# Attention row sums on VectorE instead of ScalarE's accumulated output

## The chip, the cores and the metric

The kernel runs on one core of a Trainium2 chip, as one program. The metric is the device time of that core in microseconds (us). The core's engines work side by side, each through its own list of instructions in order: TensorE (PE, with its weight loads as PEld), VectorE (DVE), ScalarE (ACT), GpSimd (POOL) and SyncE (SP), which here only issues transfers. They wait for one another on semaphores.

## What is computed

A one-layer model over 64 sequences of 128 tokens: hashed embeddings and a projection, attention with 8 heads, and a feed-forward part with emulated integer quantisation. The part that is touched is the softmax of the attention:

```python
dots = jnp.einsum('bhid,bhjd->bhij', q, k) * SCALE
bias = conv[:, dist]
attn = jax.nn.softmax(dots + bias[None], axis=-1)
out = jnp.einsum('bhij,bhjd->bhid', attn, v)
...
return out @ W_out + b_out
```

For each sequence and head there are 128 rows of 128 logits. Softmax needs each row's maximum, the exponentials and the sum of the row's exponentials.

## The kernel before

**Stages.** `prepare` folds weights; `attention` works through the 64 sequences; `feed_forward` follows when all of them are done (its input scale is a maximum over all tokens). Attention takes from about 60 to 480 us of the span.

**Pipeline over sequences.** Attention is written as slots. Slot n of an engine is its list of work at the moment when sequence n enters; each engine also works on sequences n-1, n-2 and n-3 there. Four sequences make a group, and s = n mod 4 is the place in it. Groups of four share front work (normalising, turning, projecting to keys and values), which is dealt out over the slots: VectorE's at s = 0 and s = 3, and reductions over finished rows at s = 1 and s = 2. Groups 2 to 11 run in a hardware loop of two groups per pass; the rest is written out. The order on each engine is fixed by the code; semaphores alone decide when an instruction starts.

**One sequence's way**, with the line numbers of the kernel before:
- TensorE writes the scores `ps_scores` (L595).
- VectorE adds the position bias and moves them to `lg` (L910), then takes the negated row maxima of the 8 heads in one reduction of 128 x 1024 (L920, `row_max`). The semaphore `maxed` releases ScalarE.
- ScalarE, one slot later, does 8 exponentials of 128 x 128 in place in `lg` (L742), one for each head, each with `accum_out` into `sums`. Each shows as two records, ACTIVATE and ACTIVATION_READ_ACCUMULATOR. The last one signals `exped`.
- TensorE turns the exponentials into `ps_probs` (L613) on `exped`, ScalarE copies them to `pT` (L754).
- VectorE, after `row_max` of the next sequence and front work, waits for `exped`, takes the reciprocal of the 128 x 8 sums (L933) and spreads it to `inv_wide` (L936), which signals `widened`.
- TensorE, one slot later, multiplies with the values (L631, "mix", which waits for `widened`) and turns `inv_wide` beside it (L634). ScalarE copies that to `inv_T` (L748), which comes after its exponentials of the next sequence. VectorE multiplies the two into `oT` (L917), TensorE projects `oT` to `ps_y` (L621), and VectorE adds that to the residual (L904).

**What stands in a row in one slot.** VectorE: L904, L910, a statistic (L913), L917, L920, front work, then L933 and L936. ScalarE: 8 exponentials, `inv_T`, a front copy, `pT`, and up to two more front copies, which TensorE's last front matmuls of the slot release. TensorE: scores, mix, front, turns of the exponentials, front, projection, front.

Of the kernel before, what the change touches and what calls it, by code (L numbers as in the profile page):

```python
# [5 lines left out]
ALU = mybir.AluOpType  # L6
ACT = mybir.ActivationFunctionType
F32 = mybir.dt.float32
# [5 lines left out]
AX_X = mybir.AxisListType.X  # L14
RMAX = bass.bass_isa.ReduceOp.max

P = 128
# [8 lines left out]
H = 8  # L26
# [333 lines left out]
def transposed(t, i, j, hl):  # L360

    w = (t["wup"], t["wgate"], t["wdown"])[i][:, hl, :, :].rearrange("p t n -> p (t n)")
    return w[:, j * 512:(j + 1) * 512]


def is_seq(n):

    return not isinstance(n, int) or 0 <= n < NSEQ


def wait(eng, sem, value):

    if not isinstance(value, int) or value > 0:
        eng.wait_ge(sem, value)


def attention(nc, t, a, emb, h2, h2_d, h2_saved):
# [5 lines left out]
    with ExitStack() as ctx:  # L383
        def sb(name, shape, dt):
            return ctx.enter_context(nc.sbuf_tensor(name, shape, dt))

        def sem(name):
            return ctx.enter_context(nc.semaphore(name))
# [15 lines left out]
        lg = sb("lg", [P, 2, H, P], F32)  # L404
        row_max = sb("row_max", [P, 2, H], F32)
        pT = sb("pT", [P, 2, H, P], F32)
        sums = sb("sums", [P, 2, H], F32)
        inv_sum = sb("inv_sum", [P, H], F32)
        inv_wide = sb("inv_wide", [P, 2, H * DV], F32)
        inv_T = sb("inv_T", [P, DT * P], F32)  # L410
# [25 lines left out]
        mixed = sem("mixed")  # L436
        inverted = sem("inverted")
        widened = sem("widened")
        inv_copied = sem("inv_copied")
        o_normed = sem("o_normed")  # L440
        projected = sem("projected")
# [35 lines left out]
        def before(g, k):  # L477

            if not isinstance(g, int):
                return g * UNITS + (len(units_of(-2)) + len(units_of(-1)) + k)  # L480
            return sum(len(units_of(e)) for e in range(-2, g)) + units_of(g).index(k)
# [16 lines left out]
        @block.sync  # L498
        def _(sp):
            flat_h2 = h2.rearrange("p n f -> p (n f)")  # L500
            with sp.Fori(0, NG) as g:
                part = bass.ts(g, GS * DM)
                sp.wait_ge(h2_done, g * GS + GS)
                sp.dma_start(h2_d[:, part], flat_h2[:, part]).then_inc(h2_saved, 16)
# [173 lines left out]
        @block.scalar  # L678
        def _(act):
            def unit(g, k):  # L680
                act.wait_ge(front_done, before(g, k) + 1)

            def copy_raw(G):
                unit(G - 2, RAW)
                act.copy(eT_hl[:, :], ps_f[:, RAW % 2, 0:GT // 2].bitcast(F16)).then_inc(front_read, 1)

            def copy_h(G, k):
                if k == H0:

                    wait(act, residual, G)  # L690
                    wait(act, stats1, G * 2)
                unit(G - 2, k)
                act.mul(h_res[:, 2 * (k - H0):2 * (k - H0) + 2, :], ps_f[:, k % 2, :].rearrange("p (s f) -> p s f", f=DM),
                        a["h_scale"][:, 0:1]).then_inc(front_read, 1)

            def copy_normal_split(G):
                unit(G - 1, NORMAL_SPLIT)
                act.copy(xT_hl[:, :], ps_f[:, NORMAL_SPLIT % 2, 0:GT // 2].bitcast(F16)).then_inc(front_read, 1)

            def copy_normal_whole(G, par):  # L700
                unit(G - 1, NORMAL_WHOLE)

                wait(act, scores, (G - 1) * GS)
                act.mul(xT[:, par, :], ps_f[:, NORMAL_WHOLE % 2, :], 1.0 / SC_X).then_inc(front_read, 1)

            def copy_keys(G, par, pair):
                k = Q0 + pair
                unit(G - 1, k)
                act.mul(kT[:, par, pair, :], ps_f[:, k % 2, :], 1.0 / (SC_X * SC_G)).then_inc(front_read, 1)  # L709

            def copy_values(G, par, k):
                if k == V0:

                    wait(act, mixed, (G - 1) * GS)
                unit(G, k)
                act.mul(v[:, par, 2 * k:2 * k + 2, :, :].rearrange("p s h d -> p (s h d)"), ps_f[:, k % 2, :],
                        1.0 / (SC_X * SC_V)).then_inc(front_read, 1)

            def front_units(g, s, par):

                nxt, raw = is_seq((g + 1) * GS), is_seq((g + 2) * GS)
                if s == 0 and is_seq(g * GS):
                    return [None, lambda: copy_values(g, par, V0), lambda: copy_values(g, par, V1)]
                if s == 1 and nxt:
                    return [lambda: copy_normal_split(g + 1), lambda: copy_normal_whole(g + 1, 1 - par)] + (
                        [lambda: copy_raw(g + 2)] if raw else [])
                if s == 2 and nxt:
                    return ([lambda: copy_h(g + 2, H0), lambda: copy_h(g + 2, H1)] if raw else [None]) + [
                        lambda: copy_keys(g + 1, 1 - par, 0)]
                if s == 3 and nxt:  # L730
                    return [lambda: copy_keys(g + 1, 1 - par, 1), lambda: copy_keys(g + 1, 1 - par, 2),
                            lambda: copy_keys(g + 1, 1 - par, 3)]
                return []

            def slot(g, s, par):
                n = g * GS + s
                front = front_units(g, s, par)
                if is_seq(n - 1):
                    b = (s + 1) % 2
                    act.wait_ge(maxed, n)  # L740
                    for q in range(H):
                        last = act.activation(lg[:, b, q, :], lg[:, b, q, :], ACT.Exp, bias=row_max[:, b, q:q + 1],  # L742
                                              accum_out=sums[:, b, q:q + 1])
                    last.then_inc(exped, 1)
                if is_seq(n - 2):
                    act.wait_ge(mixed, n - 1)
                    wait(act, o_normed, n - 2)
                    act.copy(inv_T[:, :], ps_o[:, DT * P:2 * DT * P]).then_inc(inv_copied, 1)  # L748
                if front and front[0]:
                    front[0]()  # L750
                if is_seq(n - 1):
                    act.wait_ge(p_turned, n)
                    wait(act, mixed, n - 2)
                    act.copy(pT[:, b, :, :].rearrange("p (u q) j -> p u (q j)", u=2), ps_p[:, :, :]).then_inc(p_copied, 1)  # L754
                for unit_read in front[1:]:
                    unit_read()

            def front0():
                copy_raw(0)
                high_weights(0)  # L760
                high_weights(1)
                copy_h(0, H0)
                copy_h(0, H1)
                high_weights(2)
                copy_normal_split(0)
                copy_normal_whole(0, 0)
                for pair in range(HP):
                    copy_keys(0, 0, pair)
                copy_raw(1)
                for n in range(3, 6):  # L770
                    high_weights(n)
                copy_h(1, H0)
                copy_h(1, H1)
                for n in range(6, 9):
                    high_weights(n)

            def high_weights(n):

                act.wait_ge(ffw_turned, n + 1)
                act.activation(transposed(t, n // 3, n % 3, 0), ps_p[:, n % 2, :], ACT.Copy, scale=SC_W).then_inc(ffw_high, 1)  # L780

            grouped(act, front0, slot)

        @block.gpsimd
# [68 lines left out]
        def _(dve):  # L853
# [42 lines left out]
            def slot(g, s, par):  # L896
                n = g * GS + s
                b = s % 2
# [31 lines left out]
                    dve.wait_ge(stats2, n - 2)  # L930
                if is_seq(n - 1):
                    dve.wait_ge(exped, n)
                    dve.reciprocal(inv_sum[:, :].rearrange("p (a u) -> p a u", u=2),  # L933
                                   sums[:, 1 - b, :].rearrange("p (u a) -> p a u", u=2)).then_inc(inverted, 1)
                    dve.wait_ge(inverted, n)
                    dve.tensor_copy(inv_wide[:, 1 - b, :].rearrange("p (h d) -> p h d", d=DV),  # L936
                                    inv_sum[:, :].unsqueeze(2).to_broadcast([P, H, DV])).then_inc(widened, 1)
# [41 lines left out]
            def low_weights(n):  # L979
# [3 lines left out]
                                         transposed(t, n // 3, n % 3, 0), ALU.mult, ALU.subtract).then_inc(ffw_low, 1)  # L983

            grouped(dve, front0, slot)


# [655 lines left out]
```

## Time and profile before

| | |
|---|---|
| median of 3 runs | 1040.15 us (1038.36 to 1040.33) |
| the profiled execution, its own time | 1042.52 us |
| its span | 1040.7 us |
| granted TensorE clock over the span | 0.971 |
| busy over the span | PE 83%, DVE 81%, ACT 69%, POOL 19% |
| 200 to 300 us (attention): busy of 100 us | ACT 89.51, DVE 83.53, PE 77.75 |
| 490 us to the end (feed-forward): busy of 551 us | PE 510.37, DVE 455.00, ACT 338.24 |

The shares over the whole span mix two stages with different limits. Between 100 and 400 us attention repeats with a period of four sequences, so a stretch of one period, read instruction by instruction, stands for most of the stage. In such a timeline a row's bracket gives the time that its engine was idle ahead of it and which instruction ended that.

### The profile page before, as it was taken

Reading aid. Unit: us, or ns where it says so; the run is one execution under the profiler, and the core shown is the slowest. Engines: PE = TensorE matmul, PEld = TensorE weight load, DVE = VectorE, ACT = ScalarE, POOL = GpSimd, SP = SyncE. Lnnn points to the kernel's source line nnn. Section 1 sums busy time; section 2 is a strip of 40 time slices with the busy share of each in tenths; the row PEclk is TensorE's granted clock in tenths of the full one; section 3 lists DMA queues with packets and bytes.
Section 4 is the critical chain, followed back from the end, with each engine's and each line's share of the span. In section 5 each row is a group of like instructions: output and inputs, shape, how many; then the busy total and the mean of one; then the engine's idle time right before and its main releaser. Section 6 shows DMA issues by size and latency. Waiting matters only on the chain.

```text
span 1040.7 us, 18380 instructions
## 1 busy us (share of the span) xinstructions
PE 867.2 (83%) x5732; PEld 510.9 (49%) x5732; DVE 837.9 (81%) x1282; ACT 722.9 (69%) x1579; POOL 201.8 (19%) x221
## 2 busy tenths in 40 slices
PE   4477777777777777773999999999979999499998
PEld 4344444444444444442344444444424444288887
DVE  4767888888888888875477768899988999978885
ACT  1368888888888888882233338888879999634332
POOL 4433333333333331100000002333310000000000
PEclk9989999999999999996899999999989999799999
DMA  7000000000000000000476778888856666747762
GB/s 231 9 6 26 26 27 25 25 25 25 25 25 25 25 26 22 21 21 27 139 256 218 249 251 281 265 283 278 286 170 191 195 200 199 278 160 238 248 216 76
DMA packets 62117, 138.43 MB, mean 133 GB/s; under 512 B 22208, under 2 KB 33792, under 8 KB 61952
## 3 DMA queue, kind: packets, MB, share of 16 engines
q1 hardware_dynamic: 59600, 135.64, 38.3%
q0 software_dynamic: 2048, 2.10, 1.0%
q8 instruction: 20, 0.33, 0.1%
q10 hardware_dynamic: 432, 0.22, 0.1%
q14 instruction: 17, 0.14, 0.0%
HBM read 65.59 MB, written 68.16 MB: 129 GB/s over the span
## 4 chain that ended last, share of the span: by engine, by line
PE 32%; DMA 7%; ACT 4%; DVE 4%; issue 3%; POOL 2%; SPq 1%; DVEq 0%; POOLq 0%; ACTq 0%
PE ps_c L1617 19%; PE ps_c L1263 12%; DMA work<-gate_scratch 6%; POOL work L1357 2%; ACT work L1316 1%; ACT work L1319 1%; DVE big L1395 1%; ACT wgate_hl L1322 1%; DMA work<-level_scratch 1%; SPq L1176 1%; DVE big L1420 0%; DVE xq_hl L1464 0%; DMA work<-work 0%; DMA level_scratch<-work 0%; DVE wgate_hl L1402 0%
## 5 line engine op out<-in xcount | busy, mean ns | idle before, releaser
L1617 PE MATMUL ps_c<-xq_hl,wup_hl 128*128 (+1 forms) x1152 | 255.4, 382 | 11.8 <-DVE amax L1390 6.0
L742 ACT ACTIVATE lg<-lg,row_max 128x128 f32<-128x128 f32 x512 | 197.4, 390 | 0.1
L1617 PEld LDWEIGHTS ps_c<-xq_hl,wup_hl 128*128 128x128 f16 x1152 | 111.6, 98 | 154.6 <-DVE amax L1390 11.9
L1263 PE MATMUL ps_c<-wdown_hl,work 128*128 128x256 f16 x1152 | 127.5, 274 | 7.5 <-DVE work L1471 7.5
L613 PE MATMUL ps_probs<-ident,lg 128*128 128x128 f32 x512 | 71.9, 285 | 73.2 <-ACT lg L742 73.1
L1617 PE MATMUL ps_c<-xq_hl,wgate_hl 128*128 (+1 forms) x576 | 127.0, 384 | 7.0 <-DVE xq_hl L1375 7.0
L1263 PEld LDWEIGHTS ps_c<-wdown_hl,work 128*128 128x128 f16 x1152 | 113.4, 98 | 21.6 <-issue 7.8
L1285 ACT COPY big<-ps_c 128x1536 f32<-128x1536 f32 x32 | 46.1, 1440 | 100.3 <-PE ps_c L1617 97.9
L1329 ACT CAST work<-xq_hl 128x1536 f16<-128x1536 int16 x32 | 47.1, 1472 | 81.8 <-DVE xq_hl L1464 81.8
L613 PEld LDWEIGHTS ps_probs<-ident,lg 128*128 128x128 f32 x512 | 56.4, 143 | 91.8 <-ACT lg L742 91.8
L742 ACT ACTIVATION_READ_ACCUMULATOR lg<-lg,row_max 128x1 f32 x512 | 97.3, 190 | 0.0
L910 DVE TENSOR_TENSOR lg<-ps_scores,pos_bias 128x1024 f32<-128x1024 f32 x64 | 78.4, 1225 | 22.1 <-PE ps_scores L595 14.5
L1617 PEld LDWEIGHTS ps_c<-xq_hl,wgate_hl 128*128 128x128 f16 x576 | 56.9, 99 | 76.9 <-DVE xq_hl L1375 7.3
L1357 POOL TENSOR_SCALAR work<-work 128x1536 uint16<-128x1536 f32 x32 | 47.1, 1473 | 233.8 <-ACT work L1295 149.3
L754 ACT COPY pT<-ps_probs 128x1024 f32<-128x1024 f32 x64 | 64.8, 1013 | 38.8 <-PE ps_probs L613 38.8
L595 PE MATMUL ps_scores<-kT,xT 64*128 64x512 f32 x256 | 74.0, 655 | 12.5 <-ACT kT L709 11.1
L920 DVE TENSOR_REDUCE row_max<-lg 128x8 f32<-128x1024 f32 x64 | 77.4, 1209 | 0.1
L1383 DVE TENSOR_REDUCE amax<-big 128x1536 f32 (+1 forms) x32 | 56.0, 1750 | 16.0 <-ACT big L1285 15.7
L621 PE MATMUL ps_y<-wo,oT 128*128 128x256 f32 x256 | 67.7, 388 | 0.9 <-DVE oT L917 0.9
L917 DVE TENSOR_TENSOR oT<-ps_o,inv_T 128x256 f32<-128x256 f32 x64 | 27.2, 425 | 48.8 <-ACT inv_T L748 48.8
L1295 ACT ACTIVATE work<-big,s_gate 128x1536 f32 (+1 forms) x32 | 50.4, 1576 | 16.6 <-POOL work L1357 13.7
L1402 DVE CUSTOM_DVE_ANT_0 wgate_hl<-wgate_hl,work,acc_p 128x1536 int16<-128x1536 int16 x31 | 56.4, 1819 | 6.2 <-POOL work L1357 5.9
(189 smaller groups left out, 1472.8 us busy)
## 6 DMA issues: line engine op xcount, KB each, us to landing
gate_scratch<-big SPq DMA_DIRECT2D x32, 768.0 KB, 3.3
work<-gate_scratch SPq DMA_DIRECT2D x32, 768.0 KB, 4.5
level_scratch<-work SPq DMA_DIRECT2D x32, 384.0 KB, 2.5
work<-level_scratch SPq DMA_DIRECT2D x32, 384.0 KB, 3.4
qu_scratch<-work SPq DMA_DIRECT2D x32, 384.0 KB, 2.6
xq_hl<-qu_scratch SPq DMA_DIRECT2D x16, 768.0 KB, 5.6
h_scratch<-big SPq DMA_DIRECT2D x16, 512.0 KB, 2.6
xq_hl<-h_scratch SPq DMA_DIRECT2D x16, 512.0 KB, 6.4
```

Of the source, the lines that this page charges most:

```text
L595: last = pe.matmul(ps_s[:, parity, :], xT[r, par, s * P:(s + 1) * P], kT[r, par, :, s * P:(s + 1) * P], start=True, stop=True)
L613: last = pe.transpose(ps_p[:, q // HP, q % HP * P:(q % HP + 1) * P], lg[:, b, q, :], t["ident32"][:, :])
L621: last = pe.matmul(ps_y[:, 0:DM], oT[:, s % 2, k * P:(k + 1) * P], a["wo"][:, k, :], start=k == 0, stop=k == DT - 1)
L742: last = act.activation(lg[:, b, q, :], lg[:, b, q, :], ACT.Exp, bias=row_max[:, b, q:q + 1], accum_out=sums[:, b, q:q + 1])
L754: act.copy(pT[:, b, :, :].rearrange("p (u q) j -> p u (q j)", u=2), ps_p[:, :, :]).then_inc(p_copied, 1)
L910: dve.tensor_tensor(lg[:, b, :, :].rearrange("p (u q) j -> p u (q j)", u=2), ps_s[:, :, :], a["bias"][:, :, :, :].rearrange("p u q j -> p ...
L920: dve.tensor_reduce(row_max[:, b, :], lg[:, b, :, :], AX_X, ALU.max, negate=True).then_inc(maxed, 1)
L1263: last = pe.matmul(ps_c[b % 2][:, s // 2, s % 2 * DM:(s % 2 + 1) * DM], o_hl[:, b % 2, xh, k * GT + s * P:k * GT + (s + 1) * P], t["wdown" ...
L1357: pool.tensor_scalar(lv[:, ch, :], sig, 65536.0, 1.0, ALU.mult, ALU.mult).then_inc(levelled, 1)
L1383: dve.tensor_reduce(amax[:, bass.ts(m, 1)], staged[:, b * NCH + ch, :], AX_X, ALU.max, apply_absolute_value=True).then_inc(g_maxed, 1)
L1402: dve.tensor_tensor_reduce(mag[:, ch, :], mag[:, ch, :], lv[:, ch, :], 1.0, 0.0 if first(m) else acc_p[:, 1 - ch:2 - ch], ALU.mult, ALU.ma ...
L1617: last = pe.matmul(ps[:, f, :], w[:, wh, k, cols], xq[:, xh, k, tok], start=i == 0, stop=i == len(terms) - 1)
```

## The change

ScalarE's exponentials no longer have the accumulated output. VectorE, after its wait for `exped`, sums the 8 x 128 exponentials of each row from `lg` in one reduction of 128 x 1024 into `sums`, signals a new semaphore `summed`, waits for it, and goes on with the reciprocal. `sums` loses its second buffer, since one engine now writes and reads it. Nothing else is touched.

```diff
-        sums = sb("sums", [P, 2, H], F32)
+        sums = sb("sums", [P, H], F32)
...
+        summed = sem("summed")
...
-                        last = act.activation(lg[:, b, q, :], lg[:, b, q, :], ACT.Exp, bias=row_max[:, b, q:q + 1],
-                                              accum_out=sums[:, b, q:q + 1])
+                        last = act.activation(lg[:, b, q, :], lg[:, b, q, :], ACT.Exp, bias=row_max[:, b, q:q + 1])
...
                     dve.wait_ge(exped, n)
+                    dve.tensor_reduce(sums[:, :], lg[:, 1 - b, :, :], AX_X, ALU.add).then_inc(summed, 1)
+                    dve.wait_ge(summed, n)
                     dve.reciprocal(inv_sum[:, :].rearrange("p (a u) -> p a u", u=2),
-                                   sums[:, 1 - b, :].rearrange("p (u a) -> p a u", u=2)).then_inc(inverted, 1)
+                                   sums[:, :].rearrange("p (u a) -> p a u", u=2)).then_inc(inverted, 1)
```

VectorE in the loop, from the middle of a slot s = 0 (the last front work, on `e_hl`) into slot s = 1, before:

```order
L862 SCALAR_TENSOR_TENSOR e_hl<-emb_rows,e_hl 128x4x64 [waits e_split]
L933 RECIPROCAL inv_sum<-sums 128x8 [waits exped,stats2]
L936 COPY inv_wide<-inv_sum 128x256 [waits inverted]
L941 BN_AGGR mv<-bn 128x2
L904 ISA [waits projected]
```

The same place after:

```order
L862 SCALAR_TENSOR_TENSOR e_hl<-emb_rows,e_hl 128x4x64 [waits e_split]
L933 TENSOR_REDUCE sums<-lg 128x8 [waits exped,stats2]
L935 RECIPROCAL inv_sum<-sums 128x8 [waits summed]
L938 COPY inv_wide<-inv_sum 128x256 [waits inverted]
L943 BN_AGGR mv<-bn 128x2
```

The wait for `exped` has moved to the new reduction, and the reciprocal carries the wait for `summed` itself.

ScalarE at s = 1 of the written-out part (`xT_hl`, `xT` and `eT_hl` are front copies), before:

```order
L742 ACTIVATE lg,sums<-lg,row_max 128x128 [waits maxed]
L742 ACTIVATE lg,sums<-lg,row_max 128x128 x7
L748 COPY inv_T<-ps_o 128x256 [waits o_normed,mixed]
L698 COPY xT_hl<-ps_front 128x512 [waits front_done]
L754 COPY pT<-ps_probs 128x1024 [waits mixed,p_turned]
```

The same place after:

```order
L743 ACTIVATE lg<-lg,row_max 128x128 [waits maxed]
L743 ACTIVATE lg<-lg,row_max 128x128 x7
L748 COPY inv_T<-ps_o 128x256 [waits o_normed,mixed]
L699 COPY xT_hl<-ps_front 128x512 [waits front_done]
L754 COPY pT<-ps_probs 128x1024 [waits mixed,p_turned]
```

The order is the same; `sums` is gone from what the exponentials write. TensorE's and POOL's lists are unchanged but for line numbers.

## Rows read from the trace of the kernel before

**Rows 1.** Busy time by stretch: stretch, length, busy us (instructions) by engine, PEclk, DMA

```profile
200.00:300.00 100.00, 77.75 (x663) 48.88 (x660) 83.53 (x186) 89.51 (x321) 33.99 (x41) 1.00 0.07 25
```

**Rows 2.** Groups, 60 to 480 us: line, instruction, shapes, count | busy us, mean ns | idle before

```profile
L742 ACT ACTIVATE lg<-lg,row_max 128x128 f32<-128x128 f32 x512 | 197.4, 390 | 0.1
L742 ACT ACTIVATION_READ_ACCUMULATOR lg<-lg,row_max 128x1 f32 x512 | 97.3, 190 | 0.0
...
L709 ACT ACTIVATE kT<-ps_front 128x512 f32<-128x512 f32 x60 | 35.8, 597 | 5.4 <-PE ps_front L558 3.5
L748 ACT COPY inv_T<-ps_o 128x256 f32<-128x256 f32 x64 | 22.6, 353 | 2.1 <-PE ps_o L634 2.1
...
L920 DVE TENSOR_REDUCE row_max<-lg 128x8 f32<-128x1024 f32 x64 | 77.4, 1209 | 0.1
L917 DVE TENSOR_TENSOR oT<-ps_o,inv_T 128x256 f32<-128x256 f32 x64 | 27.2, 425 | 48.8 <-ACT inv_T L748 48.8
```

**Rows 3.** Timeline of VectorE, s = 0 to s = 1: start us, us, instruction [idle before]

```profile
243.23 1.21 DVE L920 TENSOR_REDUCE row_max<-lg 128x8 f32<-128x1024 f32 x1
...
246.41 0.20 DVE L933 RECIPROCAL inv_sum<-sums 128x8 f32<-128x8 f32 x1
246.64 0.29 DVE L936 COPY inv_wide<-inv_sum 128x256 f32<-128x256 f32 x1
...
247.52 1.23 DVE L910 TENSOR_TENSOR lg<-ps_scores,pos_bias 128x1024 f32<-128x1024 f32 x1 [0.19 <-DVE big L904]
...
249.48 0.42 DVE L917 TENSOR_TENSOR oT<-ps_o,inv_T 128x256 f32<-128x256 f32 x1 [0.40 <-ACT inv_T L748]
249.82 1.21 DVE L920 TENSOR_REDUCE row_max<-lg 128x8 f32<-128x1024 f32 x1
```

**Rows 4.** Timeline of VectorE, the three slots before, s = 1 to s = 0

```profile
223.69 1.21 DVE L920 TENSOR_REDUCE row_max<-lg 128x8 f32<-128x1024 f32 x1
...
229.72 0.42 DVE L917 TENSOR_TENSOR oT<-ps_o,inv_T 128x256 f32<-128x256 f32 x1 [1.04 <-ACT inv_T L748]
230.06 1.21 DVE L920 TENSOR_REDUCE row_max<-lg 128x8 f32<-128x1024 f32 x1
...
236.31 0.42 DVE L917 TENSOR_TENSOR oT<-ps_o,inv_T 128x256 f32<-128x256 f32 x1 [0.87 <-ACT inv_T L748]
236.65 1.21 DVE L920 TENSOR_REDUCE row_max<-lg 128x8 f32<-128x1024 f32 x1
...
240.92 1.23 DVE L910 TENSOR_TENSOR lg<-ps_scores,pos_bias 128x1024 f32<-128x1024 f32 x1 [0.33 <-PE ps_scores L595]
...
242.89 0.42 DVE L917 TENSOR_TENSOR oT<-ps_o,inv_T 128x256 f32<-128x256 f32 x1 [0.41 <-ACT inv_T L748]
```

**Rows 5.** Timeline of VectorE near the start of attention

```profile
70.90 1.23 DVE L910 TENSOR_TENSOR lg<-ps_scores,pos_bias 128x1024 f32<-128x1024 f32 x1 [3.61 <-PE ps_scores L595]
```

**Rows 6.** Timeline of TensorE at the same place as rows 3, and in slot s = 3

```profile
236.07 1.09 PE L613 MATMUL ps_probs<-ident,lg 128*128 128x128 f32 x8 [1.33 <-ACT lg L742]
...
244.02 1.03 PE L621 MATMUL ps_y<-wo,oT 128*128 128x256 f32 x4
244.88 0.60 PE L566 MATMUL ps_front<-mv_hl,xT_hl 128*128 128x256 f16 x4
245.41 1.13 PE L595 MATMUL ps_scores<-kT,xT 64*128 64x512 f32 x4
247.08 0.64 PE L631 MATMUL ps_o<-pT,v 128*32 128x128 f32 x16 [0.53 <-DVE inv_wide L936]
247.65 0.44 PE L634 MATMUL ps_o<-ident,inv_wide 128*128 128x128 f32 x2
```

**Rows 7.** Timeline of TensorE near the end of attention

```profile
457.23 1.88 PE L613 MATMUL ps_probs<-ident,lg 128*128 128x128 f32 x8 [1.75 <-ACT lg L742]
...
473.85 1.45 PE L613 MATMUL ps_probs<-ident,lg 128*128 128x128 f32 x8 [1.89 <-ACT lg L742]
```

**Rows 8.** Busy time by stretch, columns as in rows 1

```profile
458.00:459.00 1.00, 1.00 (x7) 1.00 (x6) 1.00 (x2) 0.00 (x0) 0.00 (x0) 0.50 0.00 0
```

## The prediction

> **What bounds the kernel now.** I read the busy time by stretch first. In the middle of attention ScalarE is busy 89.5% and VectorE 83.5% of the time, TensorE 78% at the full granted clock of 1.00 [rows 1]. So two engines are close to full, and the change takes from the one and gives to the other. Feed-forward is not touched; it starts when attention ends, so what attention gains or loses moves the end one for one.
>
> Next come the groups. The 512 exponentials take 197.4 us and the reads of their accumulators 97.3 us [rows 2]. VectorE waits 48.8 us ahead of `oT` (L917), always for ScalarE's `inv_T`, which stands behind the exponentials on ScalarE [rows 2]. So ScalarE, with the turn on TensorE that it waits for, sets the pace and VectorE has idle time. How much is read from the timeline, over one period of four slots, from `row_max` at 223.69 to `row_max` at 249.82: 26.13 us [rows 3, 4]. Its idle time that another engine ends is 1.04 + 0.87 + 0.41 + 0.40 ahead of `oT` and 0.14 ahead of the bias add at 240.92 (0.33 less the 0.19 that the wait for its own residual add costs in the other slots, as at 247.52): 2.86 us [rows 3, 4]. The rest, 23.27 us, is VectorE's own work.
>
> **The change: VectorE.** Four reductions of 128 x 1024 come into each period. The nearest row is `row_max`, the same form over the same tile, 1.21 us [rows 2]. The reciprocal then waits for the sum; of such a pair the trace has reciprocal and spread, where the second starts 0.03 after the first has ended (246.41 + 0.20, then 246.64) [rows 3]. So one sum costs 1.21 + 0.03 = 1.24 us on VectorE. Bounds: 1.12 if the wait cost nothing, as `row_max` after `oT` starts 0.08 before its end (249.48 + 0.42 against 249.82) [rows 3], and 1.40 if the wait cost 0.19 like the one after the residual add [rows 3]. I take 1.24, since the wait is carried by the reciprocal itself as it is in the row.
>
> What the trace shows, then, is a wait that costs some 0.1 us against no wait. The Trainium skill, "VectorE: DVE Perf Modes", section "The DRAIN you can't avoid", says of a semaphore after each operation that it "costs nothing extra". By that page the sum would be nearer to 1.12 and the whole some 6 us lower; I follow the row.
>
> **The change: ScalarE.** The reads go. An exponential with its read takes 0.39 of start-to-start time (197.4 + 97.3 us are 294.7, but they overlap; eight of them take about 3.1). Without the read it is between 0.29 (overlapping by 0.1, as neighbouring copies do) and 0.39, so between 0 and 0.7 us for each sequence. None of it counts in the sum, if VectorE is the bound and ScalarE in time. Whether it is: take R as the start of `row_max`. `oT` ends at R + 0.08, the projection and the last front matmuls on TensorE take 0.86 + 0.60 by the starts in rows 6, ScalarE's front copy 0.60 [rows 2], so its exponentials start at about R + 2.1. They end between R + 4.6 and R + 5.3, and `inv_T` with 0.35 [rows 2] is there by R + 4.9 to 5.7. VectorE wants it for the next `oT` in the shortest slot, s = 1 to s = 2, at 229.72 - 223.69 - 1.04 + 1.24 = R + 6.2 [rows 4]. So there is 0.5 to 1.3 us of cover at the tightest place, and the waits ahead of `oT` go. If that cover were gone, all of the 2.86 us would stay and a period would cost 4 x 1.24 = 4.96 more.
>
> **The sum.** A period becomes 23.27 + 4.96 = 28.23 us, 2.10 longer than 26.13. Attention has 16 groups. In the middle 12 that makes 12 x 2.10 = 25.2 us. In the first two and the last two it is less: VectorE has longer waits there, as the 3.61 us at 70.90 [rows 5], lacks part of its front work, and the chain of exponentials, turn and copy that it waits for gets shorter by up to 0.7. Each such slot lies between -0.7 and +1.24; by the slots with and without front work I take +2 for the four groups, from -5 to +8. Together 27 us.
>
> **TensorE's clock.** The delayed `inv_wide` opens a gap on TensorE. At s = 0 the projection follows `oT`; with the starts of rows 6 (0.86, 0.53, then 1.13 for the scores) TensorE is through with the next scores at R + 2.65. The mix then waits for `widened`: before, 246.64 + 0.29 - 243.23 = R + 3.70, now R + 4.94, and the matmul starts 0.15 later as at 247.08 [rows 3, 6]. The gap of 0.53 becomes 2.4 us, once in a period. What the trace shows of such gaps: after 1.33 us of idling the turn of the exponentials runs at its usual 1.09 [rows 6]; after 1.75 it takes 1.88 and the granted clock stands at 0.50, which is 1.2 instead of 2.4 GHz; after 1.89 it takes 1.45 [rows 7, 8]. So I expect the lower level after a good part of these gaps. Its price: mix and turn of `inv_wide` take 247.65 + 0.44 - 247.08 = 1.01 [rows 6]; at 1.88 / 1.09 = 1.72 times that they end 0.73 later, and `inv_T` comes at R + 7.2 where VectorE wants it at 249.48 - 243.23 - 0.40 + 1.24 = R + 7.1 [rows 3]. That is 0.15 us. If the low clock lasts through the turn and the projection of that slot too, TensorE is some 3.2 us late there (0.7 to 0.9 for each of mix, turn and projection, and 0.2 to 0.5 for each of three front units); less the cover of 1.3 that leaves 1.7 us of waiting in the slot behind. Over 14 periods with that gap the clock costs between 0 and 24 us. I take 0.3 us each, 4 us, since the short case has its cover and the long one needs all of the slot at the low level.
>
> Against the profiled execution: 1042.52 + 27 + 4 = 1073.5 us. That execution lies 2.4 us above the median of the runs, so the forecast in terms of the median is 1040.15 + 31, **1071 us**.
>
> **Rivals.**
> - *The clock stays low through whole slots.* 14 x 1.7 = 24 in place of 4: 1091 us. For it: the gap is longer than all those after which the clock stood low. Against: while TensorE waits at s = 3 as well, a slower TensorE fills its own gaps, and the next one gets shorter.
> - *VectorE's sum is cheap, and the change pays or costs nothing.* It decides at the point where four sums fit into the idle 2.86 us: 0.71 us each, a bit over half of `row_max`. At 0.6 a period would be 23.27 + 2.4 = 25.7, 0.4 shorter, and with the shorter exponentials at the ends the time would be some 1032 us. Only a sum that runs at twice the rate of a maximum could do that; for it speaks that the spread of 256 elements takes 0.29 where `oT` with 256 takes 0.42 [rows 3], so not all forms go at one rate. Against it speaks `row_max`, the same form.
> - *The waits stay.* If ScalarE does not get ahead (a front copy that comes later than I think), the sums come on top: 64 x 1.24 = 79, 1119 us. Against: the cover of 0.5 us holds even with exponentials as long as before.
> - *The change does less than it says.* Without a shorter exponential the time would be the same as in my forecast, as it isn't on the path.
> - *The semaphore costs nothing, and more is hidden at the ends.* 48 x 0.12 = 6 less, 5 less at the ends, no clock cost: 1056 to 1066 us.
>
> **How the numbers follow.** About 0.2% (2 us) is what a measurement of this kernel can tell from no change. VectorE as the bound with little clock cost, 1066 to 1076: 0.52. Low clock through whole slots, 1076 to 1095: 0.28. A cheaper wait and more hidden, 1056 to 1066: 0.10. The waits stay, beyond 1095: 0.04. Faster by a cheap sum: 0.04, and 0.02 for a tie. The range from 1060 to 1092 leaves out about 0.15 to 0.2. Faster 0.04, same 0.02, slower 0.94.
>
> **What would show it.** Right: between 100 and 400 us VectorE near 100% busy but for its own 0.19 waits, the idle time ahead of `oT` almost gone, `sums` at 1.2 us x 64, a period of 28.2 us, ScalarE falling below 80% with waits ahead of its exponentials for `row_max`. On TensorE, gaps of about 2.4 us ahead of the mix at s = 1 and, where the clock falls, turns near 1.9 us. Wrong: sums far from 1.2 us, waits of over 0.3 us a slot ahead of `oT` while the clock is at 1.00, a period below 27.5 or above 29.5, or a feed-forward that changes its length.

## The result and the profile after

The changed kernel takes 1067.64 us (median of 4 executions, 1064.83 to 1069.92) against 1039.93 for the kernel before: 1.0268 times as long, 95% interval 1.0239 to 1.0297. The forecast was 1071, with 1060 to 1092 as its range. The profiled execution is the shortest of the four, 1064.83 us with a span of 1063.0, against 1042.52 and 1040.7 before.

First the busy time by stretch in the middle of attention (columns as in [rows 1]):

```profile
200.00:300.00 100.00, 78.68 (x628) 50.68 (x629) 94.19 (x183) 73.31 (x182) 33.12 (x39) 0.95 0.08 26
```

VectorE has gone from 83.5 to 94.2% and ScalarE from 89.5 to 73.3%. The bound has changed engines. The groups between 60 and 510 us show the same (columns as in [rows 2]):

```profile
L910 DVE TENSOR_TENSOR lg<-ps_scores,pos_bias 128x1024 f32<-128x1024 f32 x64 | 78.3, 1224 | 11.2 <-DVE big L904 8.4 <-PE ps_scores L596 2.2
L933 DVE TENSOR_REDUCE sums<-lg 128x8 f32<-128x1024 f32 x64 | 77.6, 1212 | 2.4 <-DVE bn L868 2.3
L920 DVE TENSOR_REDUCE row_max<-lg 128x8 f32<-128x1024 f32 x64 | 77.4, 1209 | 0.1
...
L917 DVE TENSOR_TENSOR oT<-ps_o,inv_T 128x256 f32<-128x256 f32 x64 | 26.3, 411 | 5.8 <-ACT inv_T L748 4.9
...
L886 DVE TENSOR_TENSOR x_dup<-emb_rows,rs 128x512 f32<-128x512 f32 x15 | 15.4, 1029 | 0.0
```

The new sum takes what `row_max` takes. The wait ahead of `oT`, 48.8 us before [rows 2], is 5.8. What is left ahead of L910 is mostly VectorE's wait for itself (8.4 of 11.2 us). One row was not foreseen: `x_dup` has a mean of 1029 ns.

ScalarE's exponentials keep their 390 ns, but without the reads they overlap, and the engine now idles ahead of `inv_T`:

```profile
L743 ACT ACTIVATE lg<-lg,row_max 128x128 f32<-128x128 f32 x512 | 155.9, 390 | 3.3 <-DVE row_max L920 3.1
...
L748 ACT COPY inv_T<-ps_o 128x256 f32<-128x256 f32 x64 | 23.2, 363 | 47.0 <-PE ps_o L635 47.0
```

VectorE's timeline from s = 0 to s = 1, the place of [rows 3]:

```profile
252.02 1.21 DVE L920 TENSOR_REDUCE row_max<-lg 128x8 f32<-128x1024 f32 x1
253.14 1.05 DVE L886 TENSOR_TENSOR x_dup<-emb_rows,rs 128x512 f32<-128x512 f32 x1
...
255.56 1.21 DVE L933 TENSOR_REDUCE sums<-lg 128x8 f32<-128x1024 f32 x1
256.81 0.20 DVE L935 RECIPROCAL inv_sum<-sums 128x8 f32<-128x8 f32 x1
257.04 0.29 DVE L938 COPY inv_wide<-inv_sum 128x256 f32<-128x256 f32 x1
...
257.93 1.22 DVE L910 TENSOR_TENSOR lg<-ps_scores,pos_bias 128x1024 f32<-128x1024 f32 x1 [0.19 <-DVE big L904]
259.07 0.42 DVE L913 BATCH_NORM_STATS2 bn<-big 128x6 f32 x1
259.40 0.41 DVE L917 TENSOR_TENSOR oT<-ps_o,inv_T 128x256 f32<-128x256 f32 x1
259.72 1.21 DVE L920 TENSOR_REDUCE row_max<-lg 128x8 f32<-128x1024 f32 x1
```

The reciprocal starts 1.25 us after the sum, and no bracket stands ahead of `oT`. The slot takes 7.70 us (6.59 before).

TensorE at the same place and in an earlier group:

```profile
200.95 1.05 PE L632 MATMUL ps_o<-pT,v 128*32 128x128 f32 x16 [2.70 <-DVE inv_wide L938]
...
202.84 1.83 PE L614 MATMUL ps_probs<-ident,lg 128*128 128x128 f32 x8
...
257.48 0.64 PE L632 MATMUL ps_o<-pT,v 128*32 128x128 f32 x16 [2.70 <-DVE inv_wide L938]
...
258.55 1.04 PE L614 MATMUL ps_probs<-ident,lg 128*128 128x128 f32 x8
```

The gap of 0.53 us [rows 6] is now 2.70. After some of these gaps the mix and the turn run at the low clock (1.05 and 1.83 us, with a granted clock of 0.54 from 200.9 to 204.6), after others at the full one (0.64 and 1.04, granted 1.00 from 257.4 to 259.5).

Where the time went, by the starts of `row_max`: from the first to that of group 2, 48.9 us in place of 51.5. From group 2 to group 14, the 12 middle groups, 338.25 in place of 313.56, so +24.7:

```profile
110.48 1.21 DVE L920 TENSOR_REDUCE row_max<-lg 128x8 f32<-128x1024 f32 x1
...
448.73 1.21 DVE L920 TENSOR_REDUCE row_max<-lg 128x8 f32<-128x1024 f32 x1
```

From there to the last `row_max` +1.0. What comes ahead of the first adds 0.5, and what comes after the last (the tail of attention and feed-forward) takes 1.3 off. Together +22.3, the difference of the spans.

### The profile page after: what moved, and what is told of

It is laid out like the page before. It is cut to its first block, busy times and chain, and to the rows that moved or that the text cites. A ratio compares the mean times of both kernels' runs of the same rounds, so it can differ in the third digit from the quotient of the medians.

```text
span 1063.0 us, 17932 instructions
## 1 busy us (share of the span) xinstructions
PE 888.4 (84%) x5732; PEld 525.2 (49%) x5732; DVE 915.0 (86%) x1346; ACT 680.3 (64%) x1067; POOL 201.3 (19%) x221
## 4 chain that ended last, share of the span: by engine, by line
PE 31%; DMA 7%; ACT 4%; DVE 4%; issue 3%; POOL 2%; SPq 1%; DVEq 0%; POOLq 0%; ACTq 0%
PE ps_c L1619 19%; PE ps_c L1265 12%; DMA work<-gate_scratch 5%; POOL work L1359 2%; ACT work L1318 1%; ACT work L1321 1%; DVE big L1397 1%; ACT wgate_hl L1324 1%; DMA work<-level_scratch 1%; SPq L1178 1%; DVE big L1422 0%; DVE xq_hl L1466 0%; DMA work<-work 0%; DMA level_scratch<-work 0%; DVE wgate_hl L1404 0%
## 5 line engine op out<-in xcount | busy, mean ns | idle before, releaser
L743 ACT ACTIVATE lg<-lg,row_max 128x128 f32<-128x128 f32 x512 | 155.9, 390 | 3.3 <-DVE row_max L920 3.1
L632 PE MATMUL ps_o<-pT,v 128*32 128x128 f32 x1024 | 44.7, 295 | 58.5 <-DVE inv_wide L938 58.5
L614 PE MATMUL ps_probs<-ident,lg 128*128 128x128 f32 x512 | 76.5, 298 | 14.4 <-ACT lg L743 14.2
L910 DVE TENSOR_TENSOR lg<-ps_scores,pos_bias 128x1024 f32<-128x1024 f32 x64 | 78.3, 1224 | 11.2 <-DVE big L904 8.4
L622 PE MATMUL ps_y<-wo,oT 128*128 128x256 f32 x256 | 71.8, 404 | 15.1 <-DVE oT L917 15.0
L632 PEld LDWEIGHTS ps_o<-pT,v 128*32 128x32 f32 x1024 | 27.3, 115 | 108.2 <-issue 92.5
L933 DVE TENSOR_REDUCE sums<-lg 128x8 f32<-128x1024 f32 x64 | 77.6, 1212 | 2.4 <-DVE bn L868 2.3
L614 PEld LDWEIGHTS ps_probs<-ident,lg 128*128 128x128 f32 x512 | 63.4, 155 | 26.7 <-ACT lg L743 26.6
```

The source lines that it names most:

```text
L614: last = pe.transpose(ps_p[:, q // HP, q % HP * P:(q % HP + 1) * P], lg[:, b, q, :], t["ident32"][:, :])
L622: last = pe.matmul(ps_y[:, 0:DM], oT[:, s % 2, k * P:(k + 1) * P], a["wo"][:, k, :], start=k == 0, stop=k == DT - 1)
L632: pe.matmul(ps_o[c * DV:(c + 1) * DV, k * P:(k + 1) * P], v[:, vpar, vs, HP * k + c, :], pT[:, b, c % 2 * HP + 2 * k + c // 2, :], start=T ...
L910: dve.tensor_tensor(lg[:, b, :, :].rearrange("p (u q) j -> p u (q j)", u=2), ps_s[:, :, :], a["bias"][:, :, :, :].rearrange("p u q j -> p ...
L933: dve.tensor_reduce(sums[:, :], lg[:, 1 - b, :, :], AX_X, ALU.add).then_inc(summed, 1)
```

## The experiments

Each is the changed kernel with the edit shown, unless it says otherwise; times are medians, ratios stand against the kernel before on the same chip.

**The change again.**

> The changed kernel once more, to have it beside the other three on one chip. Theory (VectorE's own work decides; the clock costs little): 1065 to 1070 us, a period of 28.0 to 28.5 us between 100 and 400 us, idle time of VectorE ahead of oT below 0.1 us a slot. Rival (the extra time over 1064 is TensorE's low clock): executions with a lower mean clock are the longer ones, by as much as 5 us, and VectorE waits for inv_T in them.

1066.11 us, ratio 1.0252 (1.0217 to 1.0286). The 12 middle groups take 338.42 us, 28.2 each, as in the first profile. The executions range from 1065.24 to 1068.9 at mean clocks between 0.946 and 0.957; the mean clock does not order them, so the rival in its simple form falls. One slot shows the clock all the same. The first two groups take 52.4 us here and 48.9 in the first profile. In both, TensorE has a gap of about 2.85 us near 87 us; behind it the turn runs at the full clock in the first profile (granted 1.00 from 89.8 to 93.0), and at the low clock here (0.50 from 89.6 to 95.6):

```profile
90.80 1.04 PE L614 MATMUL ps_probs<-ident,lg 128*128 128x128 f32 x8
```

```profile
91.46 1.91 PE L614 MATMUL ps_probs<-ident,lg 128*128 128x128 f32 x8
```

VectorE's next slot, here:

```profile
95.86 0.42 DVE L904 TENSOR_TENSOR big<-ps_y,big 128x256 f32<-128x256 f32 x1 [0.84 <-PE ps_y L622]
97.20 1.23 DVE L910 TENSOR_TENSOR lg<-ps_scores,pos_bias 128x1024 f32<-128x1024 f32 x1 [0.92 <-PE ps_scores L596]
99.29 0.42 DVE L917 TENSOR_TENSOR oT<-ps_o,inv_T 128x256 f32<-128x256 f32 x1 [0.53 <-ACT inv_T L748]
```

That slot takes 7.61 us in place of 5.15. So the low clock cost 2.5 us there, most of what the two profiles differ by in these groups.

**No sum at all.**

```diff
-                    dve.tensor_reduce(sums[:, :], lg[:, 1 - b, :, :], AX_X, ALU.add).then_inc(summed, 1)
-                    dve.wait_ge(summed, n)
...
             def front0():
+                dve.memset(sums[:, :], 1.0).then_inc(summed, 1)
+                dve.wait_ge(summed, 1)
                 split_raw(0, 0)
```

> ScalarE's half of the change alone: no accumulated output and no sum on VectorE either; the sums are a constant 1, so the rows of the softmax are not normalised. Theory: ScalarE with the turn set the pace before, so its 0.75 us for each sequence come off: a period of 26.13 - 3.0 = 23.1, near VectorE's own 23.0, and 995 to 1003 us. Rival (the reads of the accumulators were hidden and ScalarE was not the bound): within 3 us of 1040.

993.8 us, ratio 0.9551 (0.9522 to 0.9579). The groups of VectorE there:

```profile
L910 DVE TENSOR_TENSOR lg<-ps_scores,pos_bias 128x1024 f32<-128x1024 f32 x64 | 78.4, 1224 | 19.7 <-PE ps_scores L596 11.2 <-DVE big L904 8.0
...
L917 DVE TENSOR_TENSOR oT<-ps_o,inv_T 128x256 f32<-128x256 f32 x64 | 26.4, 413 | 7.2 <-ACT inv_T L748 6.8
```

The middle groups take 279.57 us, 23.3 each, where VectorE's own work was worked out as 23.27. That the two are so near is partly chance: VectorE still waits 11.2 us for scores there, and `x_dup` has grown to 0.89 us. The reads of the accumulators were on the path before: without them, and with nothing in their place, 46 us go, and the wait ahead of `oT` falls from 48.8 to 7.2 us.

**Half of each row.**

```diff
-                    dve.tensor_reduce(sums[:, :], lg[:, 1 - b, :, :], AX_X, ALU.add).then_inc(summed, 1)
+                    dve.tensor_reduce(sums[:, :], lg[:, 1 - b, :, 0:P // 2], AX_X, ALU.add).then_inc(summed, 1)
```

> The change with a sum over half of each row (64 of 128 exponentials), so the sums are wrong by the other half. A sum then takes 1.21 - 64 x 8 / 0.96 ns = about 0.68 us, with its wait 0.71, which is the point from which the prediction said the change would cost nothing. Theory: period 22.95 + 4 x 0.71 = 25.8, 0.3 below the kernel before, and 1028 to 1038 us. Rival (what costs is the further instruction with its wait, or the gap on TensorE, not its length): above 1048 us.

1038.75 us, ratio 0.998 (0.9959 to 1.0002).

```profile
L933 DVE TENSOR_REDUCE sums<-lg 128x8 f32<-128x512 f32 x64 | 43.4, 678 | 2.4 <-DVE bn L868 2.2
```

It is the length of the sum on VectorE that costs: 64 sums shorter by 0.53 us are 34 us, and 27 us go. With 0.68 us for the sum (0.71 with the wait, where the prediction put the turning point) the kernel as a whole is even with the one before, but not for the reason given. The middle groups take 317.55 us, 4.0 more than before, 26.5 each rather than the expected 25.8: `oT` still waits 4.8 us in them, and `x_dup` takes 4.2 us more than before, as in the change. The stretches ahead of and behind the middle groups make up for it; the first two groups take 47.6 us in place of 51.5. In the middle of attention the turning point therefore lies below 0.71.

**The sum without its wait.**

```diff
-                    dve.tensor_reduce(sums[:, :], lg[:, 1 - b, :, :], AX_X, ALU.add).then_inc(summed, 1)
+                    dve.tensor_reduce(sums[:, 1 - b, :], lg[:, 1 - b, :, :], AX_X, ALU.add).then_inc(summed, 1)
...
-                                   sums[:, :].rearrange("p (u a) -> p a u", u=2)).then_inc(inverted, 1)
+                                   sums[:, b, :].rearrange("p (u a) -> p a u", u=2)).then_inc(inverted, 1)
```

(`sums` with two buffers, set to 1 at first, which counts once on `summed`.)

> The change with two buffers of sums, where the reciprocal takes the sums of the sequence before, so that it never waits for the reduction just ahead of it; each sequence is normalised by the sums of another. Theory (a waited-for reduction costs 0.03 behind its end, an unwaited one lets the next start 0.1 before it): 0.12 to 0.13 us less for each sequence, 7 to 8 us less than the change, 1058 to 1061 us. Rival (a semaphore behind an operation costs nothing extra): 1065 to 1069 us, like the change.

1056.19 us, ratio 1.0135 (1.0102 to 1.0169), some 10 us below the change.

```profile
258.91 1.21 DVE L933 TENSOR_REDUCE sums<-lg 128x8 f32<-128x1024 f32 x1
260.04 0.20 DVE L935 RECIPROCAL inv_sum<-sums 128x8 f32<-128x8 f32 x1
```

1.13 from start to start in place of 1.25: the wait for an operation just ahead costs 0.12 us, 64 times about 8 us. The Trainium skill ("VectorE: DVE Perf Modes", section "The DRAIN you can't avoid") says that eight chained copies took the same time with a semaphore after each as with one after the last alone. This trace does not agree with that for a sum and the reciprocal that waits for it (1.25 against 1.13 us), and the measurement decides.

**Both sums.** The exponentials keep an accumulated output, into a tile that nobody reads.

```diff
-                        last = act.activation(lg[:, b, q, :], lg[:, b, q, :], ACT.Exp, bias=row_max[:, b, q:q + 1])
+                        last = act.activation(lg[:, b, q, :], lg[:, b, q, :], ACT.Exp, bias=row_max[:, b, q:q + 1],
+                                              accum_out=acc_sums[:, b, q:q + 1])
```

> VectorE's half alone: the exponentials keep an accumulated output (into a tile that nobody reads) and VectorE sums as well. Theory: ScalarE is in time either way, so 1066 to 1071 us, within 4 us of the change. Rival (it is the relief of ScalarE that holds the change at +28): up to 1040 + 64 x 1.24 = 1119 us.

1075.1 us, ratio 1.0321 (1.0285 to 1.0357): 9 us slower than the change beside it (1066.11), more than the theory allowed and far less than the rival. The middle groups take 341.96 us, 3.5 more than in the change. Of these groups, five take 6.3 to 6.4 us for the slot s = 1 to s = 2, as in the change, three 6.85 and four 7.4. One of the long ones, on VectorE, TensorE and ScalarE:

```profile
237.95 1.21 DVE L922 TENSOR_REDUCE row_max<-lg 128x8 f32<-128x1024 f32 x1
245.02 0.42 DVE L919 TENSOR_TENSOR oT<-ps_o,inv_T 128x256 f32<-128x256 f32 x1 [0.90 <-ACT inv_T L750]
```

```profile
235.71 0.64 PE L633 MATMUL ps_o<-pT,v 128*32 128x128 f32 x16 [2.58 <-DVE inv_wide L940]
...
236.78 1.60 PE L615 MATMUL ps_probs<-ident,lg 128*128 128x128 f32 x8
...
239.03 1.77 PE L623 MATMUL ps_y<-wo,oT 128*128 128x256 f32 x4
```

```profile
241.06 0.59 ACT L687 COPY eT_hl<-ps_front 128x512 f16<-128x512 f16 x1 [1.14 <-PE ps_front L521]
244.63 0.35 ACT L750 COPY inv_T<-ps_o 128x256 f32<-128x256 f32 x1
```

After the gap the turn and the projection run at the low clock, ScalarE gets its last front copy 1.14 us late, its exponentials (3.1 us with the reads) end late, and VectorE waits 0.90 ahead of `oT`. So ScalarE's relief does matter, as cover against a slow TensorE.

That is 3.5 us; the rest of the difference lies outside the middle groups. In the first and last groups ScalarE's chain sets the pace, and there the reads come back:

```profile
74.01 0.42 DVE L919 TENSOR_TENSOR oT<-ps_o,inv_T 128x256 f32<-128x256 f32 x1 [1.77 <-ACT inv_T L750]
```

The second slot takes 7.75 us (7.74 before, 6.02 in the second profile of the change), the third 6.59 (6.58 and 5.84), and two slots near the end 6.12 and 6.59 (5.42 and 5.72 in the change): 4.0 us together.

**The gap filled.**

```diff
+                    if s == 1 and is_seq(n):
+                        for _ in range(16):
+                            pe.matmul(ps_o[:, 0:P], t["ident32"][:, :], t["ident32"][:, :], start=True, stop=True)
                     pe.wait_ge(widened, n - 1)
```

> The change with 16 idle matmuls of 128 x 128 on TensorE at s = 1, ahead of the wait for widened, which fill the gap of 2.7 us; their product is overwritten. Theory (the low clock after the gap costs 0.3 us of waiting ahead of oT in some of the groups): the granted clock stays at 1.00 between 100 and 400 us, 1 to 4 us less than the change, 1062 to 1066 us. Rival (the clock takes no time at all): no difference, 1066 to 1068 us. Second rival (the low clock is behind most of the 28 us): below 1055 us.

1077.63 us, ratio 1.033 (1.0292 to 1.0369). The filler was sized wrong:

```profile
259.51 3.84 PE L607 MATMUL ps_o<-ident 128*128 128x128 f32 x32
263.28 0.64 PE L635 MATMUL ps_o<-pT,v 128*32 128x128 f32 x16
```

The 16 products are 32 matmuls and run beyond `widened`, so the mix comes late and the time says nothing about the clock.

> The variant with both sums (accumulated output kept, and VectorE's reduction; 1075.1 us) with the same 16 idle matmuls at s = 1. Theory (it is slower than the change because TensorE's low clock after the gap eats the cover that the longer exponentials leave): back to 1064 to 1068 us, and the waits of 0.9 us ahead of oT at s = 2 are gone. Rival (it is slower because the longer exponentials sit on the path at the full clock): 1072 to 1077 us.

The same filler in the variant with both sums: 1082.34 us, ratio 1.0404 (1.0364 to 1.0444). The time expected for it fell too, for the same reason. The other half of its expectation came true: the waits of 0.9 us ahead of `oT` at s = 2 are gone, and the slots from s = 1 to s = 2 in the middle groups are all between 6.26 and 6.42 us. So with TensorE at the full clock the reads cost nothing there. In groups 2 to 10 without low clock the periods of both filled versions lie between 28.73 and 28.86 us, with and without the reads on ScalarE, and the middle groups as a whole differ by 0.4 us; the first two groups differ by 3.4.

**The gap filled in part** (8 products).

> The change with 8 idle products at s = 1 in place of 16; the 16 took 3.84 us and ran 1.1 us beyond the gap, which is what made that variant 10 us slower. 8 should take 1.9 us and end 0.7 us ahead of widened. Theory (the low clock costs the change a few waits ahead of oT): clock 1.00 between 100 and 400 us, the slots from s = 1 to s = 2 all at 6.4 us, 1062 to 1066 us. Rival (it costs nothing): 1066 to 1068 us. Second rival (idle matmuls cost as much as the low clock): above 1069 us.

1062.24 us, ratio 1.0228 (1.0192 to 1.0264). The granted clock is 0.98 between 100 and 400 us: it still falls once in some four periods, at another place (turns of 1.91 us at 163.3, 276.0 and 388.6). The middle groups take 335.94 us, 2.3 less than in the change, and the slots from s = 1 to s = 2 there are all between 6.26 and 6.42. The intervals of this variant and of the change overlap, so the gain in time (some 4 to 5 us by the medians) is likely, not certain; that the waits after low-clock slots went is in the trace.

**POOL's addition moved.** In the change, `x_dup` takes 1.05 us, and POOL's addition of the output bias overlaps it:

```profile
251.28 2.36 POOL L815 TENSOR_TENSOR big<-h_res,bout_row 128x1024 f32 x1
```

It ends at 253.64, 0.50 after `x_dup` has started. Before the change it ended 0.1 us ahead of `x_dup`, since VectorE then had its waits in between.

```diff
-                if s == 0 and is_seq(n + GS):
-                    add_bias(g + 1)
...
                     if s == 1:
                         copy_row_numbers(g + 3, 1 - par)
+                        add_bias(g + 1)
                         gather(1 - par, 0)
                         gather(1 - par, 1)
```

(with the same at s = 1 for the last groups, which don't gather.)

> The change with POOL's addition of the output bias to the residual (L815) moved from the start of slot s = 0 to slot s = 1, behind VectorE's x_dup. Theory (x_dup takes 1.05 in place of 0.68 us since POOL's addition, which also reads and writes SBUF, now overlaps it by 0.5 us): x_dup falls back to 0.68, 14 x 0.37 = 5 us less than the change, 1060 to 1063 us. Rival (x_dup is slow for another reason, such as the sum that was put next to it): x_dup stays near 1.05 and the time at 1065 to 1068 us.

1083.12 us, ratio 1.0396 (1.0362 to 1.043): 16 us worse. `x_dup` is back at 0.68, but the addition met something else:

```profile
265.93 2.34 POOL L815 TENSOR_TENSOR big<-h_res,bout_row 128x1024 f32 x1 [0.36 <-POOL row_numbers L804]
```

```profile
266.92 1.50 DVE L939 COPY inv_wide<-inv_sum 128x256 f32<-128x256 f32 x1
```

The spread takes 1.50 in place of 0.29 us, ending just behind the addition (268.42 against 268.27).

> The change with POOL's addition of the output bias (L815) behind the first two gathers of slot s = 1, so that it meets neither x_dup nor the spread of the reciprocals (which took 1.50 in place of 0.29 us, 13 times, in the first attempt at moving it). Theory (what POOL's addition runs beside decides): x_dup at 0.68 and every inv_wide at 0.29 us, 4 to 6 us less than the change, 1060 to 1063 us. Rival (the addition costs VectorE the same wherever it stands): 1065 us or more, with another instruction of VectorE longer than in the change.

With the addition behind both gathers: 1062.65 us, ratio 1.0226 (1.0187 to 1.0266).

```profile
L939 DVE COPY inv_wide<-inv_sum 128x256 f32<-128x256 f32 x64 | 20.0, 313 | 2.2
...
L887 DVE TENSOR_TENSOR x_dup<-emb_rows,rs 128x512 f32<-128x512 f32 x15 | 11.2, 746 | 0.0
```

`x_dup` has lost 4.2 of its 15.4 us, the spread gained about one, and the median is 3.5 to 5 us below the change (intervals overlap). Three of the 15 still meet the addition. Where POOL's addition runs decides which operation of VectorE grows.

**Sums on TensorE.** A version made from the kernel before, without accumulated outputs:

```diff
-                for k in range(DT):
-                    last = pe.transpose(ps_o[:, (DT + k) * P:(DT + k + 1) * P],
-                                        inv_wide[:, b, k * P:(k + 1) * P], t["ident32"][:, :])
+                for k in range(DT):
+                    for c in range(HP):
+                        last = pe.matmul(ps_o[c * DV:(c + 1) * DV, (DT + k) * P:(DT + k + 1) * P], ones_w[:, :],
+                                         pT[:, b, c % 2 * HP + 2 * k + c // 2, :], start=True, stop=True)
...
-                    dve.wait_ge(inv_copied, n - 1)
+                    dve.wait_ge(mixed, n - 1)
+                    dve.reciprocal(inv_T[:, :], ps_o[:, DT * P:2 * DT * P]).then_inc(inv_copied, 1)
+                    dve.wait_ge(inv_copied, n - 1)
```

> A version meant to beat both: no accumulated output and no sum on VectorE; TensorE multiplies a matrix of ones with the turned exponentials, 8 further matmuls in the mix in place of the two turns of inv_wide, so the sums lie in PSUM in the layout of oT, and VectorE takes their reciprocal from there just ahead of the product. ScalarE's copy inv_T goes too. Theory (the pace is set by the fuller of VectorE's own 23 us a period and ScalarE's chain, both near 23): period 22.8 to 23.6, 985 to 1002 us, like the variant without any sums (993.8 us). Rival (a reciprocal of 128 x 256 is slow, or the wait for the mix now stands on VectorE's way): above 1010 us.

1085.25 us, ratio 1.0427 (1.0401 to 1.0453). One row says why:

```profile
L914 DVE RECIPROCAL inv_T<-ps_o 128x256 f32<-128x256 f32 x63 | 110.5, 1753 | 6.1 <-PE ps_o L633 0.2
```

A reciprocal of 128 x 256 takes 1.75 us, on the engine that is the bound; 8 for each row instead of 256 took 0.20.

**Two heads on VectorE**, six by the accumulated output, from the kernel before:

```diff
+                        kept = {} if q < 2 else {"accum_out": sums[:, b, q:q + 1]}
-                        last = act.activation(lg[:, b, q, :], lg[:, b, q, :], ACT.Exp, bias=row_max[:, b, q:q + 1],
-                                              accum_out=sums[:, b, q:q + 1])
+                        last = act.activation(lg[:, b, q, :], lg[:, b, q, :], ACT.Exp, bias=row_max[:, b, q:q + 1], **kept)
...
                     dve.wait_ge(exped, n)
+                    dve.tensor_reduce(sums[:, 1 - b, 0:2], lg[:, 1 - b, 0:2, :], AX_X, ALU.add).then_inc(summed, 1)
+                    dve.wait_ge(summed, n)
```

> Two of the eight heads are summed on VectorE, six by ScalarE's accumulated output. Theory (VectorE gets 0.41 + 0.03 us for each sequence, ScalarE loses 2 x 0.095): VectorE's own work 22.95 + 4 x 0.44 = 24.7, ScalarE's chain 26.13 - 0.76 = 25.4, so a period of 25.4 and 1026 to 1034 us, faster than both. Rival (a sum on VectorE costs at any size, by its wait or the gap that it opens): 1040 us or more.

1027.64 us, ratio 0.9882 (0.9857 to 0.9907): 1.2% less than before, and less than the change.

```profile
200.00:300.00 100.00, 79.43 (x677) 50.35 (x675) 92.74 (x207) 89.71 (x299) 37.33 (x44) 1.00 0.07 23
```

```profile
L918 DVE TENSOR_TENSOR oT<-ps_o,inv_T 128x256 f32<-128x256 f32 x64 | 26.7, 418 | 15.0 <-ACT inv_T L749 14.6
...
L934 DVE TENSOR_REDUCE sums<-lg 128x2 f32<-128x256 f32 x64 | 26.3, 412 | 2.4 <-DVE bn L869 2.3
```

The middle groups take 304.71 us, 25.4 each, as forecast. Both engines are near 90%, and the clock stays at 1.00.

## Why the prediction was right, and where a step missed

- **The bound changes from ScalarE to VectorE: shown.** Without any sum a period is 23.3 us, with half a sum 26.5, with the whole sum 28.2 (forecast 28.23), against 26.13 before.
- **Price of a sum, 1.24: right.** 1.21 + 0.04 in the trace, and the run without the wait gives its 0.12.
- **The middle groups: 25.2 us for the sums and 3.6 for the clock (12 x 0.3), 28.8 in all; measured 24.7, which holds the clock's part too.** That 24.7 is so near to 25.2 is luck: several misses cancel. From start to start, the 48 sums take 59.9 us there (forecast 59.5). VectorE's own work shrinks more than the brackets told: they count idle time from the end of the row ahead, while an instruction that needn't wait starts 0.08 before that end (`oT` 0.33 us after the statistic at 259.07, which lasts 0.42). Four vanished waits gave 0.3 us a period more. The one period that was read also stood for groups in which `oT` had waited longer: 34.9 us in all 12 before, not 12 x 2.72 = 32.6. Against it stands `x_dup`, longer by about 0.35 us a period (4.2 us) for POOL's addition: taking VectorE's waits out let it arrive while the addition still ran. The prediction had not looked at what runs on POOL beside VectorE.
- **The first and last groups, +2 (from -5 to +8): measured** -2.6 at the start and +1.0 at the end in the first profile, +0.9 and +0.6 in the second.
- **The gap on TensorE and the clock, 4 us: the mechanism is right, the size somewhat high for the middle groups.** The gap was forecast at 2.4 and is 2.7 (`x_dup` again). The clock falls after many of these gaps. In the middle groups `oT` waits 1.4 us in all in the first profile and 1.7 in the second, at most 0.46 at once; with the gap filled in part they are shorter by 2.3 us, against 3.6 forecast. The long case, a whole slot at the low level, is seen in the first two groups, at 2.5 us for the slot behind. Its working has a slip: 3.2 less the cover of 1.3 is 1.9 and not 1.7, so that rival stood for 27 us and 1094, not for 24 and 1091.
- **The step that failed is in the rivals: "Without a shorter exponential the time would be the same as in my forecast, as it isn't on the path".** With the reads kept it is 1075.1 us, 9 more than the change beside it. Two things were missed. In the middle groups I had priced the cover (0.5 us at the tightest place) at the full clock and the low clock against the larger cover of 1.3, and not the two together: a low-clock slot eats more than 0.5, and 3.5 us come of it. In the first and last groups ScalarE is still on the path, as the prediction's own sum says of them (a chain shorter by up to 0.7), and the reads cost some 4 us there.
- **Total.** +31 was forecast, of which 27 for the sums and 4 for the clock. The medians give +27.7 and, in the second set, +25.8. The two profiles of the change have the middle groups within 0.2 us of each other; their first two groups differ by 3.5 us, 2.5 of it the slot behind one low-clock stretch. The difference between the other executions was not traced.

## What to carry to other kernels

Moving work off a full engine pays only up to the idle time of the engine that gets it, in the same stretch; here that was worked out as 0.71 us a sequence for a reduction of 1.21, and in the middle groups it was less, since a sum of that length still made them 4.0 us longer. Of the splits tried, two of the eight heads on VectorE was the one that paid (1027.64 us); other shares were not run. Read the idle time from one period of the timeline, then ask what else the receiving engine will meet when its waits are gone: another engine's access to the same memory, and idle gaps that it opens on TensorE. Cover on an engine off the path is worth what the worst slot eats of it, not the mean one.

## What the runs showed of the hardware

- POOL's addition of 128 x 1024 and VectorE disturb each other, depending on VectorE's operation: a product of two SBUF tiles (`x_dup`) took 1.05 for 0.68 us with 0.5 us of overlap, a copy of 128 x 256 took 1.50 for 0.29 and ended 0.15 us behind the addition, while the reductions and the bias add beside it kept their durations. In the change each of the 15 `x_dup` ended 0.55 us behind the addition, for overlaps from 0.35 to 2.26 us. That looks like an operation that is held until the addition is done, and not like two that share.
- After gaps of 2.7 us on TensorE the granted clock fell in some periods (the turn at 1.83 us) and not in others (1.04), within one execution.
- VectorE's reciprocal costs 1753 ns for 128 x 256 from PSUM, against 1212 for a sum over 128 x 1024.
- A sum over 256, 512 and 1024 elements for each partition takes 412, 678 and 1212 ns: 1.04 ns an element and some 145 ns besides.
